# Linear experts: weight load and the parts of x and of the first two expert pairs moved beside the router stage

**Trace summary.** How to read it: one execution, slowest core, us unless ns; L and a number is a source line. 1 busy time by engine, 2 the same in 40 slices (tenths; PEclk the granted TensorE clock), 3 DMA queues, 4 the chain that set the end, 5 groups by cost and what they waited for, 6 DMA issues and landing times. The chain is left out here.

```text
span 2592.0 us, 38383 instructions
## 1 busy us (share of the span) xinstructions
PE 2013.3 (78%) x11770; PEld 1355.0 (52%) x11814; DVE 1749.2 (67%) x4105; ACT 1082.9 (42%) x1794; POOL 730.9 (28%) x662
## 2 busy tenths in 40 slices
PE   6899946997799953329939749999994888873788
PEld 3233335884233332328826639999994332242677
DVE  5777656776677754752244568888887588854675
ACT  3355521003355541113315237777773355541344
POOL 2200000002200013324412025555552354435424
PEclk9799987998799976659969969999997899996899
DMA  4333108006433200023340035555463523305862
GB/s 152 104 80 71 45 10 356 1 0 205 138 68 77 49 16 6 9 91 113 107 162 1 5 144 193 217 187 225 181 227 100 161 71 78 70 20 201 292 198 64
DMA packets 167484, 291.17 MB, mean 112 GB/s; under 512 B 43568, under 2 KB 134192, under 8 KB 160688
## 3 DMA queue, kind: packets, MB, share of 16 engines
q1 hardware_dynamic: 145792, 159.91, 20.4%
q0 software_dynamic: 21552, 129.58, 14.0%
HBM read 208.13 MB, written 74.19 MB: 109 GB/s over the span
## 5 line engine op out<-in xcount | busy, mean ns | idle before, releaser
L1204 PE MATMUL l2f_e_banks<-l2f_e_xT,l2f_e_w1p 128*128 128x256 f32 x2208 | 271.4, 285 | 1.8 <-DVE l2f_e_w1p L1377 1.8
L1204 PEld LDWEIGHTS l2f_e_banks<-l2f_e_xT,l2f_e_w1p 128*128 128x128 f32 x2208 | 269.2, 194 | 2.2 <-issue 2.2
L943 PE MATMUL l0f_e_po<-l0f_e_w_parts,l0f_e_x_parts 128*128 128x512 f32 x768 | 177.3, 394 | 44.4 <-DVE l0f_e_w_parts L971 44.4
L648 DVE CUSTOM_DVE_ANT_0 l1x_a_junk<-l1x_a_s,l1x_mb 128x512 bf16<-128x512 f32 x256 | 164.8, 688 | 62.5 <-PE l1x_a_s L545 62.4
L648 DVE CUSTOM_DVE_ANT_0 l0x_a_junk<-l0x_a_s,l0x_mb 128x512 bf16<-128x512 f32 x256 | 164.8, 688 | 59.4 <-PE l0x_a_s L545 59.4
L943 PEld LDWEIGHTS l0f_e_po<-l0f_e_w_parts,l0f_e_x_parts 128*128 128x128 f32 x768 | 146.1, 190 | 75.3 <-issue 44.6
L652 DVE TENSOR_REDUCE l3x_a_maxes<-l3x_a_s 128x1 f32<-128x512 f32 x256 | 158.3, 681 | 35.3 <-PE l3x_a_s L545 35.3
L620 ACT ACTIVATE l1x_a_prob<-l1x_a_st 128x1024 f32<-128x1024 f32 x128 | 130.8, 1026 | 112.9 <-PE l1x_a_st L560 112.0
L620 ACT ACTIVATE l0x_a_prob<-l0x_a_st 128x1024 f32<-128x1024 f32 x128 | 130.8, 1026 | 112.8 <-PE l0x_a_st L560 111.9
L620 ACT ACTIVATE l3x_a_prob<-l3x_a_st 128x1024 f32<-128x1024 f32 x128 | 126.3, 1024 | 104.4 <-PE l3x_a_st L557 104.4
L1383 DVE TENSOR_TENSOR l2f_e_ht<-l2f_e_hidden,l2f_e_ht 128x256 fp32r<-128x256 f32 x184 | 162.9, 894 | 1.3 <-ACT l2f_e_ht L1265 0.6
(11 more groups left out here) (569 smaller groups left out, 4480.8 us busy)
## 6 DMA issues: line engine op xcount, KB each, us to landing
leaf_x<-l0f_e_zero SPq DMA_DIRECT2D x12, 1024.0 KB
l3f_t_xg<-leaf_x SPq DMA_DIRECT2D x21, 512.0 KB
leaf_y<-l3f_t_y SPq DMA_DIRECT2D x21, 512.0 KB, 3.8
l3f_t_table<-tleaf SPq DMA_DIRECT2D x3, 3080.0 KB, 17.1
l1f_w<-e1rows SPq DMA_DIRECT2D x8, 1024.0 KB, 5.0
norm<-back SPq DMA_DIRECT2D x16, 512.0 KB, 7.5
qk_parts<-l0x_p_parts POOLq DMA_DIRECT2D x16, 384.0 KB, 3.5
l0x_qs<-qk_parts SPq DMA_DIRECT2D x96, 64.0 KB, 2.9
```

The source lines that it names most:

```text
L648: dve.tensor_tensor_reduce(out=junk[:, T % 2, :], in0=ps_s[:, T % SBANKS, :], in1=mb[:, (g // GROUPS * TPB if per_row else 0) + qt, :], sc ...
L943: mm = pe.matmul(po[:, t % BANKS, :], x_parts[:, xp, c, t * P:(t + 1) * P], w_parts[u][:, wp, c, :], start=n == 0 and c == 0, stop=n == le ...
L1204: mm = pe.matmul(ph[n][:, s % HB, 0:BW], w1p[:, wp, c, n, j, :], xT[u][:, xp, c, b * BW:(b + 1) * BW], start=i == 0 and c == 0, stop=i == ...
```

**Timings so far.**

| what | value |
|---|---|
| time, median of 3 runs | 2596.95 us (2596.09 to 2601.99) |
| profiled execution's own time | 2593.59 us |
| its span | 2592.0 us |
| PE busy | 2013.3 us (78%) |
| DVE busy | 1749.2 us (67%) |
| ACT busy | 1082.9 us (42%) |
| POOL busy | 730.9 us (28%) |

**Reference program.**

```python
logits = jnp.einsum('bsh,eh->bse', tokens, router_w) + router_b
probs = jax.nn.softmax(logits, axis=-1)
top_p, top_i = jax.lax.top_k(probs, TOP_K)
top_p = top_p / (jnp.sum(top_p, axis=-1, keepdims=True) + EPS)
...
gate = gate.at[jnp.arange(T)[:, None], flat_i].add(flat_p)
acc = jnp.maximum(jnp.sum(gate, axis=-1), EPS)
out = jnp.zeros_like(x)
for e in range(E):
    out = out + x @ expert_w[e] * gate[:, e:e + 1]
out = (out / acc[:, None]).reshape(B, S, H)
out = out + EPS * jnp.sum(top_p, axis=-1, keepdims=True)
```

**Patch.** A new object, `ExpertStart`, owns the weights' buffer, the parts of x and the two buffers of weight parts, which now exist during the router stage too. In the router stage SyncE issues the weight load behind the router's three loads, ScalarE makes the high parts behind its Exp (four pieces of x, then two pairs of weights), and GpSimd makes the low parts, which VectorE made before. The expert stage starts with those parts there: its load, its first copies and subtractions and TensorE's waits for x are gone, and the semaphores for the first two pairs are counted up at its start.

```diff
@@ router_stage
+        if start:
+            start.signals(st)
...
                 sp.dma_start(ranks[:], a[f"ranks{E}"]).then_inc(loaded, DMA)
+                if start:
+                    start.load(sp)
...
                 pool.memset(w[:, :, E:], 0.0).then_inc(padded, 1)
+                if start:
+                    start.lows(pool)
...
                 act.activation(pr[:], lg[:], ACT.Exp).then_inc(exp_done, 1)
+                if start:
+                    start.highs(act)
...
+class ExpertStart:
+    def __init__(self, nc, ctx, k, expert_w, E):
...
+        self.w = sb("w", [P, DC, E, D])
+        self.x_parts = sb("x_parts", [P, 2, DC, B * S], F32R)
+        self.w_parts = [sb(f"w_parts{u}", [P, 2, DC, 2 * D], F32R) for u in range(2)]
...
+    def load(self, sp):
+        for c in range(DC):
+            sp.dma_start(self.w[:, c], self.expert_w[:, c * P:(c + 1) * P, :].rearrange("e p n -> p e n")).then_inc(self.w_loaded, DMA)
+
+    def pieces(self):
+        for b in range(B):
+            row = slice(b * S, (b + 1) * S)
+            yield self.x_parts[:, :, :, row], self.k.XNT[:, :, row]
+        for u in range(2):
+            yield self.w_parts[u], self.raw(u)
+
+    def highs(self, act):
+        for n, (parts, x) in enumerate(self.pieces()):
+            if n == B:
+                act.wait_ge(self.w_loaded, DC * DMA)
+            act.copy(parts[:, 0], x).then_inc(self.high_done, 1)
+
+    def lows(self, pool):
+        for n, (parts, x) in enumerate(self.pieces()):
+            pool.wait_ge(self.high_done, n + 1)
+            pool.tensor_tensor(parts[:, 1], x, parts[:, 0].bitcast(F32), ALU.subtract).then_inc(self.low_done, 1)
...
@@ linear_experts_stage
-                for c in range(DC):
-                    sp.dma_start(w[:, c], expert_w[:, c * P:(c + 1) * P, :].rearrange("e p n -> p e n")).then_inc(w_loaded, DMA)
...
-                            if u == 0:
-                                pe.wait_ge(x_low, t // TPB + 1)
...
-                for b in range(B):
-                    act.copy(x_parts[:, 0, :, b * S:(b + 1) * S], k.XNT[:, :, b * S:(b + 1) * S]).then_inc(x_high, 1)
-                    if b == 0:
-                        act.wait_ge(w_loaded, DC * DMA)
-                        for u in range(2):
-                            act.copy(w_parts[u][:, 0], raw(u)).then_inc(w_high, 1)
+                act.sem_inc(w_high, 2)
...
-                dve.sem_inc(w_low, 1)
+                dve.sem_inc(w_low, 2 + 1)
...
-                for b in range(B):
-                    dve.wait_ge(x_high, b + 1)
-                    row = slice(b * S, (b + 1) * S)
-                    dve.tensor_tensor(x_parts[:, 1, :, row], k.XNT[:, :, row], x_parts[:, 0, :, row].bitcast(F32),
-                                      ALU.subtract).then_inc(x_low, 1)
-                    if b == 0:
-                        low(0, 0)
-                        low(1, 1)
                 dve.tensor_tensor(k.X[:], k.X[:], over(floor[:], D), ALU.add).then_inc(floor_added, 1)
```

More of the change, by code:

```diff
@@ L783, in _, with router_stage @@
                     dve.tensor_copy(*bank(n)).then_inc(dve_evac, 1)
-def router_stage(nc, k, name, a, src_T, rw, rb, E, K, kind, gate_col, gates, floor=None, pick=None, rows=None):
+def router_stage(nc, k, name, a, src_T, rw, rb, E, K, kind, gate_col, gates, floor=None, pick=None, rows=None, start=None):
     EPS = 1e-10
@@ L889, with sb, raw, signals @@
 PARTS = ((0, 0), (0, 1), (1, 0))
-def linear_experts_stage(nc, k, name, expert_w, gates, floor, E):
+class ExpertStart:
+    def __init__(self, nc, ctx, k, expert_w, E):
+        def sb(name, shape, dt=F32):
+            return ctx.enter_context(nc.sbuf_tensor("l0f_" + name, shape, dt))
+        self.k, self.expert_w = k, expert_w
+        self.w = sb("w", [P, DC, E, D])
+        self.x_parts = sb("x_parts", [P, 2, DC, B * S], F32R)
+        self.w_parts = [sb(f"w_parts{u}", [P, 2, DC, 2 * D], F32R) for u in range(2)]
+    def raw(self, pair):
+        return self.w[:, :, at(2 * pair, 2), :].rearrange("p c e n -> p c (e n)")
+    def signals(self, st):
+        self.w_loaded, self.high_done, self.low_done = st.sem("w_loaded"), st.sem("high_done"), st.sem("low_done")
+    def load(self, sp):
[16 more added lines that the diff above has]
+            pool.tensor_tensor(parts[:, 1], x, parts[:, 0].bitcast(F32), ALU.subtract).then_inc(self.low_done, 1)
+def linear_experts_stage(nc, k, name, start, gates, floor, E):
     BANKS, FILLS, FILL = 8, 4, 8 * P
     with Stage(nc, name) as st:
-        w = st.sb("w", [P, DC, E, D])
-        x_parts = st.sb("x_parts", [P, 2, DC, B * S], F32R)
-        w_parts = [st.sb(f"w_parts{u}", [P, 2, DC, 2 * D], F32R) for u in range(2)]
+        raw, x_parts, w_parts = start.raw, start.x_parts, start.w_parts
         zero = st.sb("zero", [P, FILL_ROWS * D // (P * FILLS)])
@@ L905, in linear_experts_stage @@
         stats_done, floor_added = st.sem("stats_done"), st.sem("floor_added")
[L906 to L910, removed]
+        full, evac, x_step, w_high, w_low, zero_ready, filled = (st.sem(n) for n in (
+            "full", "evac", "x_step", "w_high", "w_low", "zero_ready", "filled"))
         with nc.Block() as block:
@@ L1441, in expert_layer_0 @@
         floor = ctx.enter_context(nc.sbuf_tensor("l0f_floor", [P, TILES], F32))
-        router_stage(nc, k, "l0f_r", a, k.XNT, a["r0w"], a["r0b"], 16, 6, "probs", 4, gates, floor)
-        linear_experts_stage(nc, k, "l0f_e", a["e0w"], gates, floor, 16)
+        start = ExpertStart(nc, ctx, k, a["e0w"], 16)
+        router_stage(nc, k, "l0f_r", a, k.XNT, a["r0w"], a["r0b"], 16, 6, "probs", 4, gates, floor, start=start)
+        linear_experts_stage(nc, k, "l0f_e", start, gates, floor, 16)
 def expert_layer_2(nc, k, a):
```

**After the run.** New time over old: 0.9976, so close to no change.

The changed kernel takes 2587.18 us (median of 16 runs, 2583.72 to 2593.34), the kernel before, run beside it, 2594.1 us (median of 16, 2586.43 to 2601.99). The ratio is 0.9976 with a 95% interval of 0.9966 to 0.9987: faster by about 6.2 us (the two medians alone are 6.9 us apart), where 16.2 us were forecast. The profiled execution took 2585.85 us.

The account below looks back on a forecast made before the run. The prediction took TensorE to bound the expert stage and VectorE's chain the router stage. TensorE starting at 396.3 instead of 412.5 gives 16.2 us; the time before less that is 2580.8 us, forecast as 2581, range 2576 to 2587 us.

Parts of the forecast that it names:

- The waiting that goes away: Expert stage opening: TensorE no longer waits for weights and first parts, starting at about 396.3 instead of 412.5, 16.2 us sooner.
- GpSimd as the slow link: Router stage: GpSimd's six subtractions take 15.8 us together, ending at about 387, some 8 us ahead of VectorE's chain.
- The router stage keeps its length: Router stage: its length is set by VectorE's chain of small operations, which still ends at 395.1.
- a doubt worth 4 us: Router stage: GpSimd and VectorE could slow each other while both run; if 4 us come of it, 2585 us.
- The row: Layer 2, where both engines make low parts: VectorE takes only 679 ns for 128x512, cited against mutual slowing.
- The way to the other side: Router stage: VectorE's chain and GpSimd hold each other up, losing 17 to 25 us, about 2600 us; within 0.3% 0.04, slower 0.02.
- TensorE's slow first matmuls: Expert stage start: TensorE rests before the stage in both kernels, so its slow first matmuls stay; no gain or loss counted.

**Why the prediction was too hopeful.**

**The waiting that goes away: right.** The forecast had TensorE wait 16.4 us after the expert stage opened, for the weight load and the first parts, and start at once with the change, 16.2 us sooner. It starts 0.39 us after the opening, and 16.04 us are gone. The weights were there 14.1 us after their issue, as forecast, and no longer on TensorE's path.

**GpSimd as the slow link, done in time: right.** Six subtractions of 128x1024 were estimated at 15.8 us, ending some 8 us ahead of the router's VectorE chain. They took 14.7 us (9.72 + 5.00), and nobody waited for them.

**The router stage keeps its length: wrong, and this is the main cause.** The forecast's sum took the length of VectorE's chain in the router as fixed, with nothing for what GpSimd's subtractions beside it would do to it. It named such a slowdown as a doubt worth 4 us, and held it small by one row: in layer 2, where both engines make low parts, a VectorE subtraction of 128x512 takes 679 ns. With the change VectorE's 61 instructions of the router stage take 35.11 instead of 24.26 us, the stage grows by 11.28 us, and of the 16.04 us won only 4.76 are left, or 5.94 with the small term below. That GpSimd's subtractions do it, and nothing else that was moved, is shown from both sides: with the subtractions back on VectorE and load and copies still early, VectorE's time in the router is 24.27 us and the kernel takes 2578.82 us (ratio 0.9949); with the subtractions alone added to the kernel before, the router grows by 7.76 us and the kernel by 8 to 9 us (ratio 1.0035). How they do it: an operation of VectorE with two inputs in SBUF, or an fp32 copy, that comes while GpSimd subtracts waits until that instruction ends. With one long subtraction of 9.02 us a single VectorE operation of 0.42 us lasted 8.92 us. The forecast's time was also counted from 2596.95 us, a median of three runs, and the kernel before took 2594.1 us beside the changed one: the gain missed by 10 us, the time (2581 forecast, 2587.18 measured) by 6 us.

**The row was the wrong witness, and the right one stood beside it.** The page before lists two VectorE subtractions of layer 2. The one of 128x512 (L1377, mean 679 ns) is the one the forecast used. The other (L1383, 128x256) has a mean of 894 ns, although it has half the elements, and an operation of that size takes 424 ns in the router. Their spreads in the kernel before (x times: min/median/max in ns) tell why:

```profile
L1377 DVE TENSOR_TENSOR l2f_e_w1p<-l2f_w,l2f_e_w1p x184: 674/678/693, 1534.8 to 1951.5; 128x512 fp32r<-128x512 f32 x184
...
L1383 DVE TENSOR_TENSOR l2f_e_ht<-l2f_e_hidden,l2f_e_ht x184: 410/417/3434, 1542.2 to 1963.1; 128x256 fp32r<-128x256 f32 x184
```

The first hardly varies, and in the whole trace not one of the 184 shares a moment with one of GpSimd's 92 subtractions (L1175), so its 679 ns say nothing of a meeting. The second has a median of 417 and a maximum of 3434 ns. Of its 184, 114 are undisturbed; the 70 that last over 0.45 us all began while a GpSimd instruction ran, 61 of them beside a subtraction, and all 70 ended 0.28 to 0.29 us after a subtraction did. One of them in the timeline of the kernel before:

```profile
1751.06 2.55 POOL L1175 TENSOR_TENSOR l2f_e_w2p<-l2f_w,l2f_e_w2p 128x512 fp32r<-128x512 f32 x2
1751.20 2.70 DVE L1383 TENSOR_TENSOR l2f_e_ht<-l2f_e_hidden,l2f_e_ht 128x256 fp32r<-128x256 f32 x1
...
1754.40 0.41 DVE L1383 TENSOR_TENSOR l2f_e_ht<-l2f_e_hidden,l2f_e_ht 128x256 fp32r<-128x256 f32 x1
```

Two GpSimd subtractions run from 1751.06 to 1753.61, and VectorE's 0.42 us operation, issued at 1751.20, ends at 1753.90: it waited for both, though the second subtraction began after it. The Trainium skill, "SBUF — State Buffer", section "SBUF: two separate sides", says that whichever of the two starts first "gets the pair for the whole instruction" and the other is blocked. This row agrees as to the first subtraction, and shows VectorE held behind the second as well. The nine longest (3.40 to 3.43 us) are not explained so far: they began about 0.6 us ahead of the first of two subtractions, beside a GpSimd instruction for an indirect transfer, and why they were held that early no run here tried.

**The way to the other side was named, with the wrong size.** The forecast's worst case had the two engines hold each other up until 17 to 25 us were lost, and the forecast gave 94 chances in 100 to a gain of over 0.3%, where 0.24% came out. The loss was 11.28 us, two thirds of the lower figure, and should have been a main case and not a tail. An estimate could have been had from that spread and the six subtractions: if each holds one VectorE operation for almost its own length, up to the 15.8 us forecast for them are lost, which is nearly the whole gain of 16.2 us; 10.87 us were measured.

**A small term not foreseen.** The forecast let TensorE's slow first matmuls stay as they were. From the first matmul on, the expert stage was 1.18 us shorter (178.54 instead of 179.72 us), with a granted clock of 0.81 instead of 0.69 in its first 10 us. The changed kernel with one long GpSimd subtraction for x, where the first parts are also ready at the opening, has the same 178.54 us and 0.82; with the low parts back on VectorE it is 179.69 us and 0.70, and with GpSimd's subtractions added to the kernel before 179.38 us and 0.73. So the gain goes with the parts being ready, in one profile of each kernel; by what way the clock comes up sooner is not shown.

**What to carry to other kernels.**

Before work is moved to GpSimd beside a chain of VectorE, look at what the chain is made of: two-input operations in SBUF and fp32 copies pay for most of the time that GpSimd subtracts (10.85 us in 14.7 here), reductions pay nothing. Moving only the load and ScalarE's copies ahead gave 0.51%, twice the whole change's 0.24%, although VectorE then made the first low parts itself, 2.72 us of them ahead of the first matmul. And to see whether two engines disturb each other, read an operation's spread, or a mean against another of the same size, and not a mean by itself.

**What the runs showed of the hardware that was not expected.**

The cost is set by whole instructions and not by shares: GpSimd took about as long for four subtractions (9.72 us) as for the same data in one (9.02 us), while VectorE's held operations went to four to eight times their length behind the short ones, and to 21 times behind the long one. A held two-input operation ended about 0.3 us after GpSimd's instruction.

A GpSimd instruction that only writes holds some VectorE operations as well. In the kernel before, at the opening of the next layer, GpSimd's memset runs from 592.23 for 3.52 us, to 595.75, and the first two of VectorE's scalings with one tensor input are then (min/median/max in ns):

```profile
L185 DVE TENSOR_SCALAR norm<-X,l1x_ln_rstd,l1x_ln_shift x2: 700/1078/1455, 594.4 to 595.8; 128x256 f32<-128x256 f32 x2
```

The first, issued at 594.43, lasted 1455 ns and so ended at 595.89, just after the memset; the median of the eight is 402 ns. In the other four profiles the same operation beside the same memset lasted 1451 to 1456 ns. Two-input operations are not held by a memset. The addition of the floor to `k.X`, with two inputs in SBUF, runs beside the expert stage's memset in the changed kernel (409.41 to 412.07) and with no GpSimd work beside it in the kernel before; first the changed kernel, then the kernel before:

```profile
409.63 4.43 DVE L1019 TENSOR_TENSOR X<-X,l0f_floor 128x4096 f32<-128x4096 f32 x1 [1.21 <-PEq L58]
```

```profile
416.83 4.42 DVE L992 TENSOR_TENSOR X<-X,l0f_floor 128x4096 f32<-128x4096 f32 x1
```

The Trainium skill, "SBUF — State Buffer", section "Who interferes with whom", has operations with one input contend in their two-port modes alone, and two-input ones with GpSimd's reads alone. Both are in line with these rows, 1455 ns for the one and 4.43 beside 4.42 us for the other; in which mode the scaling ran, no row tells.
